# Flamingo block, two layers: the first attention's loop written out, and the next pair's scores issued before a pair's output projection

## The diff under test

The scores of pair p+1 are issued by TensorE right after the values of pair p+1 and ahead of the transposes of pair p's output and of its projection; those two move from banks 3 and 0 to banks 5 and 7. VectorE takes the maxima and subtracts them (`shift_scores`) ahead of pair p's y and its update of X. The tokens for the transposes are cast one pair further ahead. The hardware loops over the pairs on four engines become Python loops, so that the instructions of each pair are written out.

```diff
         def attn0_step(f):
-            return ([(f"s{s}{m}", 2 * s + m) for s in range(2) for m in range(2)] + f[0] + [("pT00", 0), ("pT01", 1)]
-                    + f[1] + [("pT10", 2), ("pT11", 3)] + f[2] + [("o0", 0), ("o1", 1)] + f[3] + [("ointT", 3), ("y", 0)])
+            return (f[0] + [("pT00", 0), ("pT01", 1)] + f[1] + [("pT10", 2), ("pT11", 3)] + f[2] + [("o0", 0), ("o1", 1)]
+                    + f[3] + scores0 * bool(f[3]) + [("ointT", 5), ("y", 7)])
...
 # sync engine
-            with sp.Fori(1, QUADS - 1) as i:
-                sp.wait_ge(ctx_copied, i + 1)
-                load_ctx(i + 1)
+            for pair in range(2, QUADS):
+                sp.wait_ge(ctx_copied, pair)
+                load_ctx(pair)
...
 # ScalarE
-            with act.Fori(0, QUADS - 1) as i:
-                attend0(attn0, i, True)
+            for pair in range(QUADS - 1):
+                attend0(attn0, pair, True)
...
 # TensorE
-            def attend0(stage, i, front, pair):
-                of_front(Stage.wait_emptied, pe, "qT", stage, attn0, i)
-                of_front(Stage.wait_emptied, pe, "kT", stage, attn0, i)
+            def scores(stage, i, pair):
+
+                stage.wait_emptied(pe, "qT", i)
+                stage.wait_emptied(pe, "kT", i)
                 pe.wait_ge(kheads_ready, pair * (H0 - 1) + (H0 - 1))
                 for s in range(2):
                     for m in range(KD):
...
+            def attend0(stage, i, front, pair):
                 if front:
                     tokens_T(stage, i, pair + 1)
                     context_T(stage, i, pair + 1)
...
                 if front:
                     values(stage, i)
+                    scores(stage, i, pair + 1)
                 pe.wait_ge(oint_ready, pair + 1)
-                transposes(stage, "ointT", i, psum_bf[3], [...], ident_bf)
+                transposes(stage, "ointT", i, psum_bf[5], [...], ident_bf)
...
-                    ins = product(psum[0][:, bass.ts(s, D)], [(ointT[:, s, k, :], wp0T[:, k, :]) for k in range(KD)])
+                    ins = product(psum[7][:, bass.ts(s, D)], [(ointT[:, s, k, :], wp0T[:, k, :]) for k in range(KD)])
...
+            scores(attn0_head, 0, 0)
+            for pair in range(QUADS - 1):
+                attend0(attn0, pair, True, pair)
...
 # VectorE
                 if front:
                     values(stage, i)
+                    if pair + 2 < QUADS:
+                        tokens(pair + 2)
+                    shift_scores(stage, i)
...
                 stage.wait_full(dve, "y", i)
-                step(stt(y_tok[:, 0, :], psum[0][:, 0:D], oscale[:, 0:1], sp_bc[:, :], ALU.mult, ALU.mult))
+                step(stt(y_tok[:, 0, :], psum[7][:, 0:D], oscale[:, 0:1], sp_bc[:, :], ALU.mult, ALU.mult))
```

More of the change, by code:

```diff
@@ L1 @@
-from contextlib import ExitStack, contextmanager
+from contextlib import ExitStack
 import numpy as np
@@ L23 @@
 N_CONSTS = 27
-ATTN0_STEPS = 16
 FACTORS_BY_PAIR = ((0, 1), (2, 3, 4, 5), (6, 7, 8, 9))
@@ L81, in __init__ @@
     def __init__(self, eng, sem):
-        self.eng, self.sem, self.n, self.i, self.per = eng, sem, 0, None, 0
+        self.eng, self.sem, self.n = eng, sem, 0
     def __call__(self, ins):
@@ L88, in settle @@
     def settle(self):
-        self.eng.wait_ge(self.sem, self.n if self.i is None else self.i * self.per + self.n)
+        self.eng.wait_ge(self.sem, self.n)
     def then(self, ins):
@@ L93, in then @@
         self.settle()
[L95 to L102, removed]
 def flamingo_two_layers(nc, x, ctx_tokens, g_xattn, g_ffn, l0x, l0f, l1x, l1f, out):
@@ L441, in flamingo_two_layers @@
         front0 = [[("xintT", 4), ("ctxT", 6)], [("q", 4), ("kT", 5)], [("qT", 4)], [("v0", 6), ("v1", 7)]]
+        scores0 = [(f"s{s}{m}", 2 * s + m) for s in range(2) for m in range(2)]
         def attn0_step(f):
-            return ([(f"s{s}{m}", 2 * s + m) for s in range(2) for m in range(2)] + f[0] + [("pT00", 0), ("pT01", 1)]
-                    + f[1] + [("pT10", 2), ("pT11", 3)] + f[2] + [("o0", 0), ("o1", 1)] + f[3] + [("ointT", 3), ("y", 0)])
-        attn0_head = banks.stage(sum(front0, []))
+            return (f[0] + [("pT00", 0), ("pT01", 1)] + f[1] + [("pT10", 2), ("pT11", 3)] + f[2] + [("o0", 0), ("o1", 1)]
+                    + f[3] + scores0 * bool(f[3]) + [("ointT", 5), ("y", 7)])
+        attn0_head = banks.stage(sum(front0, []) + scores0)
         attn0 = banks.stage(attn0_step(front0), QUADS - 1)
@@ L900, in exps @@
                 for m in range(KD):
-                    stage.wait_emptied(act, f"s{s}{m}", i)
+                    if stage is attn0 and i == 0:
+                        attn0_head.wait_emptied(act, f"s{s}{m}")
+                    else:
+                        attn0.wait_emptied(act, f"s{s}{m}", i - 1 if stage is attn0 else QUADS - 2)
                 act.activation(probs[:, s, :], shifted[:, s, :], ACT.Exp, scale=float(DH) ** -0.5).then_inc(probs_ready, 1)
@@ L918, in attend0 @@
                 stage.wait_full(act, "ointT", i)
-                stage.empty(copy(ointT[:, :, :, :], psum_bf[3][:, 0:512].rearrange("p (a k t) -> p a k t", a=2, k=KD)), "ointT")
+                stage.empty(copy(ointT[:, :, :, :], psum_bf[5][:, 0:512].rearrange("p (a k t) -> p a k t", a=2, k=KD)), "ointT")
             copy_ctxT(attn0_head, 0)
@@ L1263, in attend0 @@
                     values(stage, i)
+                    scores(stage, i, pair + 1)
                 pe.wait_ge(oint_ready, pair + 1)
-                transposes(stage, "ointT", i, psum_bf[3], [oint[:, s, bass.ts(k, P)] for s in range(2) for k in range(KD)], ident_bf)
-                if stage is attn0:
+                transposes(stage, "ointT", i, psum_bf[5], [oint[:, s, bass.ts(k, P)] for s in range(2) for k in range(KD)], ident_bf)
+                if pair == 0:
                     prologue.wait_emptied(pe, "wpT1")
@@ L1282, in _ @@
             queries_T(attn0_head, 0, 0)
-            with pe.Fori(0, QUADS - 1) as i:
-                attend0(attn0, i, True, i)
+            scores(attn0_head, 0, 0)
+            for pair in range(QUADS - 1):
+                attend0(attn0, pair, True, pair)
             attend0(attn0_tail, 0, False, QUADS - 1)
@@ L1732, in values, with shift_scores @@
                             stage.empty(ins, f"v{s}")
-            def attend0(stage, i, front, pair):
-                if front:
-                    tokens(pair + 1)
+            def shift_scores(stage, i):
                 for s in range(2):
@@ L1762, in attend0 @@
                     values(stage, i)
+                    if pair + 2 < QUADS:
+                        tokens(pair + 2)
+                    shift_scores(stage, i)
                 if not front:
                     row_stats(range(NT - 2))
-                if stage is attn0:
+                if pair == 0:
                     prologue.wait_emptied(dve, "sp")
                 stage.wait_full(dve, "y", i)
-                step(stt(y_tok[:, 0, :], psum[0][:, 0:D], oscale[:, 0:1], sp_bc[:, :], ALU.mult, ALU.mult))
-                stage.empty(stt(y_tok[:, 1, :], psum[0][:, D:2 * D], oscale[:, 1:2], sp_bc[:, :], ALU.mult, ALU.mult), "y")
+                step(stt(y_tok[:, 0, :], psum[7][:, 0:D], oscale[:, 0:1], sp_bc[:, :], ALU.mult, ALU.mult))
+                stage.empty(stt(y_tok[:, 1, :], psum[7][:, D:2 * D], oscale[:, 1:2], sp_bc[:, :], ALU.mult, ALU.mult), "y")
                 step.settle()
@@ L1783, in _ @@
             values(attn0_head, 0)
-            with step.loop(QUADS - 1, ATTN0_STEPS) as i:
-                attend0(attn0, i, True, i)
+            tokens(1)
+            shift_scores(attn0_head, 0)
+            for pair in range(QUADS - 1):
+                attend0(attn0, pair, True, pair)
             attend0(attn0_tail, 0, False, QUADS - 1)
```

## The computation

```python
x = x + tanh(g_xattn[0]) * L0_xattn(layernorm(x), ctx)      # the changed part
x = x + tanh(g_ffn[0])   * L0_ffn(layernorm(x))              # 8 experts, top 1, and a shared one
x = x + tanh(g_xattn[1]) * L1_xattn(layernorm(x), ctx, ctx)
x = x + tanh(g_ffn[1])   * L1_ffn(layernorm(x))              # 8 low-rank experts, top 2

def L0_xattn(x, cond):
    q = qdq(x) @ qdq(wq).T + bq
    k, v = split(cond @ wkv.T + bkv)
    attn = softmax(einsum('bnhd,bmhd->bhnm', q, k) / 4)
    o = einsum('bhnm,bmhd->bnhd', attn, v)
    return qdq(o) @ qdq(wp).T + bp
```

## Where the time went without the edit

| | before |
|---|---|
| time, median of 3 runs | 580.39 us (576.41 to 581.02) |
| the profiled execution: its time, its span | 581.78 us, 579.8 us |
| busy: TensorE matmul / weight load | 456.1 us (79%) / 355.1 us (61%) |
| busy: VectorE / ScalarE / GpSimd | 314.9 us (54%) / 251.1 us (43%) / 198.3 us (34%) |
| busy from 60 to 75 us: TensorE / VectorE / ScalarE | 13.79 / 10.21 / 13.50 us |
| busy from 75 to 90 us: TensorE / VectorE / ScalarE | 11.49 / 9.67 / 7.55 us |
| TensorE's granted clock, 45 to 60 / 60 to 105 us | 0.89 / 1.00 |

### Its profile

The page is one execution under the profiler, slowest core; times in us unless marked ns, Lnnn a source line. Parts: engine busy times, 40 slices in busy tenths (PEclk is TensorE's granted clock), DMA queues, the critical chain, the costliest instruction groups (busy, mean ns, idle before and its releaser), DMA issues.

```text
span 579.8 us, 9431 instructions
## 1 busy us (share of the span) xinstructions
PE 456.1 (79%) x2639; PEld 355.1 (61%) x2640; DVE 314.9 (54%) x711; ACT 251.1 (43%) x554; POOL 198.3 (34%) x193
## 2 busy tenths in 40 slices
PE   3588968637987889146886599967999999999980
PEld 2446746526544445035664488856888888888870
DVE  5875686475221222346566545716666666667750
ACT  2537756213222223213343127645566666666640
POOL 4100000010860000435000100027688888888732
PEclk9969999658898999658999659985999999999995
DMA  7990000013597221359920124455555555555513
GB/s 225 337 360 15 18 0 1 0 52 113 183 375 235 72 69 54 90 113 222 206 59 2 53 93 187 162 186 200 149 164 164 162 166 165 163 163 162 155 19 90
DMA packets 39526, 78.29 MB, mean 135 GB/s; under 512 B 4617, under 2 KB 31249, under 8 KB 39441
## 3 DMA queue, kind: packets, MB, share of 16 engines
q0 software_dynamic: 11840, 45.36, 28.1%
q1 hardware_dynamic: 27664, 32.67, 17.0%
HBM read 58.22 MB, written 20.84 MB: 136 GB/s over the span
## 4 chain that ended last, share of the span: by engine, by line
PE 63%; DVE 12%; ACT 9%; issue 7%; DMA 6%; POOL 1%; POOLq 0%; DVEq 0%; SPq 0%; ACTq 0%
PE bank L1167 16%; PE bank L1543 12%; PE bank L1160 12%; PE bank L1339 6%; ACT att L884 5%; PE bank L1534 4%; PE bank L1535 3%; DMA rings<-expert_inputs 3%; PE bank L1489 2%; PE bank L1491 2%; PE bank L1490 2%; DMA x_and_xn<-in_x 2%; DVE wB_parts L1926 1%; PE bank L1259 1%; PE bank L1234 1%
## 5 line engine op out<-in xcount | busy, mean ns | idle before, releaser
L711 POOL TENSOR_TENSOR rstd<-var_eps,minus_half 128x8 f32<-128x8 f32 x4 | 6.6, 1661 | 172.2 <-DVE var_eps L1688 172.2
L1339 PE MATMUL bank<-region,small_rings 128*128 (+1 forms) x96 | 52.4, 632 | 6.8 <-issue 5.7
L1160 PE MATMUL bank<-ident,rings 128*128 128x128 f32 x166 | 32.2, 300 | 29.9 <-issue 20.8
L802 POOL TENSOR_TENSOR early<-early 128x512 f32<-128x512 f32 (+1 forms) x46 | 52.0, 1154 | 7.8 <-ACT early L1076 7.2
L1543 PE MATMUL bank<-base_down_hi,hidT_hi 128*128 128x320 f32 x161 | 53.5, 333 | 1.2 <-DVE hidT_lo L2079 1.2
L2043 DVE TENSOR_TENSOR early<-bank,proj 128x512 f32<-128x512 f32 (+1 forms) x92 | 52.8, 616 | 2.3 <-PE bank L1535 1.8
L1160 PEld LDWEIGHTS bank<-ident,early 128*128 128x128 f32 x241 | 30.5, 153 | 32.1 <-issue 22.9
L1543 PE MATMUL bank<-base_down_lo,hidT_hi 128*128 128x320 f32 x161 | 49.7, 309 | 0.0
L1543 PE MATMUL bank<-base_down_hi,hidT_lo 128*128 128x320 f32 x161 | 49.7, 309 | 0.0
L1160 PE MATMUL bank<-ident,early 128*128 128x128 f32 x241 | 39.4, 297 | 11.9 <-POOL tile_expert L671 9.2
L794 POOL DMA_INDIRECT sum_rows<-yrow,add_ids x23 | 37.1, 1613 | 23.9 <-DVE yrow L2067 21.1
(11 more groups left out here) (277 smaller groups left out, 1105.2 us busy)
## 6 DMA issues: line engine op xcount, KB each, us to landing
base_rows<-proj SPq DMA_DIRECT2D x8, 896.0 KB, 3.6
region<-in_L_ffn_gate_B POOLq DMA_DIRECT2D x2, 1792.0 KB, 16.3
region<-in_L_ffn_up_B POOLq DMA_DIRECT2D x2, 1792.0 KB, 33.4
rings<-expert_inputs SPq DMA_DIRECT2D x24, 128.0 KB, 2.1
expert_outputs<-yrow SPq DMA_DIRECT2D x24, 128.0 KB, 1.7
expert_inputs<-yrow SPq DMA_DIRECT2D x2, 1024.0 KB, 8.0
region<-in_L_ffn_gate_w SPq DMA_DIRECT2D x2, 1024.0 KB, 8.9
region<-in_L_ffn_up_w SPq DMA_DIRECT2D x2, 1024.0 KB, 9.9
```

The costliest lines, as they stand in the source:

```text
L802: pool.tensor_tensor(hid[:, t % 2, lo:hi], act_g[:, t % 2, lo:hi], hid[:, t % 2, lo:hi], ALU.mult).then_inc(hid1_ready, 1)
L1160: ins = pe.transpose(out[0:blk.shape[1], at:at + rows], blk, idt[0:rows, 0:rows])
L1339: ins = pe.matmul(psum[bank][:, 0:2 * F0], xT[:, s, k, :], wgu0[:, bass.ds(e * (KD * 2 * F0) + k * 2 * F0, 2 * F0)], start=(k == 0), stop= ...
```

## On the chip

The edit saved 1.3% of the run time.

| | before | after |
|---|---|---|
| median | 581.21 us (20 runs, 576.41 to 585.74) | 573.55 us (20 runs, 570.30 to 576.75) |
| ratio | | 0.9868, 95% interval 0.9846 to 0.9890 |
| profiled execution: its time, its span | 581.78, 579.8 us | 571.22, 569.2 us |

The account below looks back on a forecast made before the run. No engine is full; one serial loop between pairs of the first attention sets the period, 21.35 us. Boundary gains of 2 x 1.85 + 2.9 = 6.6 us, less 0.6 us for TensorE's clock, lead to 574.4 us, range 570.0 to 580.5.

Parts of the forecast that it names:

- schedule gain of 6.6 us: Sum over the first attention's three boundaries between pairs: 2 x 1.85 + 2.9 us, before 0.6 us off for TensorE's clock.
- The key heads' end sets the scores, and VectorE starts near a microsecond later: Between pairs: scores start near 74.9 instead of 77.22 us, VectorE's eight passes near 75.8 instead of 79.60.
- 1.85 us at each of two boundaries, 2.9 at the third: Gains between pairs of the first attention; at the third, VectorE's passes bound, second exponential near 103.0 instead of 105.90 us.
- Why 1.85: First two boundaries: ScalarE's copy, then exponential, 2.35 us earlier; about 0.5 us waiting for the tokens' transposes leaves 1.85.
- Writing the loops out saves tenths of a microsecond: Hardware loops over the first attention's pairs written out: claimed to save tenths of a microsecond.
- The feared rival: Five engines' written-out programs stall on fetching instructions; with low-clock scores (about 2 us each), 586 us; slower by over 1%: 0.10.
- 0.6 us off for the slow clock of the first boundary: First boundary: projection's transposes now wait for the scores, so a slow TensorE stretch is paid in full; 0.6 us deducted.
- Later work moves along: Work behind the first attention starts on this stage's events and should move with it; no separate size given.

## Afterwards

### Why the prediction was right

It forecast 574.4 us, within 570.0 to 580.5, by a schedule gain of 6.6 us less 0.6 for the clock, counted from 580.39 us. The kernel took 573.55 us against 581.21: the gain was 7.7 us and not 6.0. That the forecast time lies within 0.9 us is in part luck, since it was counted from a time 0.8 us too low. The main cause is the one forecast: the next pair's scores no longer wait for the projection and for VectorE's update of X. Between the first pair's key heads (the sixteen writes of the keys, once for each head, that ScalarE makes in every pair) and the fourth pair's last exponential the trace is 7.01 us shorter (45.33 against 52.34), close to the 7.7 us between the medians. With the new order and the loops of the first two pairs kept, 574.30 us and 5.5 of the 7.0 us are there; with the old order and the loops written out, 579.40 us and 0.74 us.

- *The key heads' end sets the scores, and VectorE starts near a microsecond later.* So it is: scores 0.1 us behind the key heads, first pass 1.2 us behind them (4.7 before).
- *1.85 us at each of two boundaries, 2.9 at the third.* Measured 2.04, 2.03 and 2.94.
- *Why 1.85: this step was off in its reason.* The forecast put the limit on ScalarE, which would copy the output, take the exponential 2.35 us earlier (5.1 us behind the key heads' end), and wait 0.5 us for transposed tokens. The exponential came 4.6 us behind the key heads' end, where it was 7.5 before, so it gained 2.84 us. But the next key heads began 7.3 us behind it instead of 6.5, and 2.84 less 0.82 is the 2.02 measured. The new limit is VectorE, which has eight passes (maxima and subtractions), y (the output projection's result), the update of X and then the queries in a row, from 54.28 to 63.75, while ScalarE waits 0.56 us for the queries' transposes. The update of X left the stretch ahead of the maxima and came back ahead of the queries. That the sum came out nearly the same, by another engine, is luck.
- *Both halves are needed.* With only TensorE's scores put back behind the projection the kernel took 581.29 us, as slow as before the change. Part of that belongs to the new banks: the transposes of the output now share bank 5 with the keys and wait for the key heads, so that the copy began 0.6 us behind these instead of as they ended. The banks were not moved back alone, so the scores' own share is not measured. With only VectorE's update put back ahead of the maxima it took 598.25 us against 585.32 for the kernel before on that chip, since VectorE then waits for a projection that stands behind 3.65 us of scores. Both of these kernels kept the new banks, the earlier cast of the tokens and the written-out loops, so those alone do not make the gain.
- *Writing the loops out saves tenths of a microsecond.* Alone it shortened the stage's three boundaries by 0.74 us, and the median moved by 0.28% with an interval that includes no change. Under the new order it is worth more, 1.5 us in the trace of a kernel whose first two pairs were looped, so the forecast, tenths of a microsecond, was too low there. That kernel's median, 574.30 us, still has nearly all of the gain. The feared rival, engines that stall on fetching the longer programs, did not come: the instruction queue q8 moved 14 packets after, 11 before, and in the chain after, from 45 to 126 us, no idle piece is longer than 0.57 us.
- *0.6 us off for the slow clock of the first boundary.* After the change all three boundaries' scores took 3.65 us at full clock, so no loss came. Nor had the slow scores cost anything before: the first boundary, 14 of its 16 matmuls in 4.36 us, took 21.36 us, and the second, at full clock, 21.35. Where the maxima stand ahead of the update of X it can cost something: with the scores put back behind the projection, a boundary with scores of 5.35 us took 21.89 us, one with 3.65 took 21.02.
- *Later work moves along.* From the second layer norm's statistics to the end 456.6 us before, 456.8 after. That the two agree so well is partly luck: over the eight traces this stretch, with the same work in each, took 455.1 to 460.5 us, and 459.2 in the kernel with the new order and two looped pairs.

What the forecast did not have is TensorE's clock behind the last exponential: the stretch to the statistics took 17.30 us at a granted clock of 0.53 before, 14.00 us at 0.77 after, 3.3 us for the same work. With the 7.0 us of the boundaries and a first key heads' end 0.5 us earlier, less 0.2 us behind the statistics, this makes up the 10.6 us between the traces; but the medians differ by 7.7. The profiled execution after lies 2.3 us below its kernel's median, that of before 0.6 us above its own. With products that nobody reads added to the kernel before in TensorE's idle time the stretch took 13.84 us at 0.86 and the median did not move (0.9998, 0.9967 to 1.0030); in that trace the clock had dipped already during the scores ahead and was back at full before the first added product. The old order with its loops written out had 13.95 us at 0.83 without any. So that clock is no proven part of the measured gain. What the traces do show is where the fall of the clock lies: before, at 107 us, ahead of the 64 output matmuls; after, between 104 and 107 us, behind them. The Trainium skill, "TensorE: Matmul & The Clock Gate", Part 1, says that the array runs at half rate by default and that sustained activity releases it. The traces fit that where the clock came back during scores that kept TensorE busy without a break, but the same old order shows 0.53, 0.54 and, written out, 0.83 in the stretch behind the last exponential. What decides between these from execution to execution is open.

### What to carry to other kernels

When a stage's engines are all partly idle, write down the serial loop that closes on itself from one turn to the next, and move what the next turn does not need out of it, on every engine that meets it: moved on one engine alone, it made the other wait (581.3 us against 581.4 and 598.3 against 585.3 here, for the two halves). Then follow what was moved to where it lands, since it may stand in the loop again on another engine. And before a difference between two traces is put down to a change, set each profiled execution beside the median of its kernel.

### What was unexpected in the hardware

- Two idle times of TensorE of 2.05 and 1.55 us, with 1.1 us of transposes between them, preceded a stretch at the lower clock in both traces of the kernel before: its 64 small output matmuls took 5.84 us instead of 3.3. They are not enough by themselves: with the loops written out the idle times were 1.76 and 1.56 us and the same matmuls took 3.27 us.
- A stretch 3.5 us shorter in one trace (13.84 us instead of 17.30, in the kernel with three added products that nobody reads) went with a median of ten executions that stayed where it was.
- Work that is the same in all eight traces, from the second layer norm's statistics to the end, took 455.1 to 460.5 us, and 455.1 to 459.4 on one chip. A difference of two traces holds this scatter too.
- A hardware loop's cost depends on what it holds: 0.74 us over the stage's boundaries in the old order, 1.5 us in the new (20.29 and 19.87 us a turn instead of 19.32), where scores start some 0.25 us later behind the key heads and VectorE idles 0.56 and 0.20 us between the update of X and the queries.
